# Convolution channels as 128 + 64 instead of 96 + 96, in an audio block of convolution, attention and mixture of experts

## Chip, cores and metric

The kernel runs on one core of a Trainium2 chip, in one launch, all in float32. The metric is the device time of that core in microseconds. Before the change three timed runs gave 682.45, 683.17 and 685.41 us, so the median is 683.17.

## What is computed

The input x has 8 batches of 750 positions with 192 channels. A batch passes three parts; only the first is changed:

```python
h = transpose(x, (0, 2, 1))                      # channels first
h = depthwise_conv(h, w_dw, taps=7, "SAME") + b_dw   # each channel by itself
h = einsum("od,bds->bos", w_pw, h) + b_pw        # pointwise: 192 x 192
h = relu(h)
h = max over pairs of positions                  # 750 -> 375 positions
y = real(fft2(h over positions and channels))
h = layernorm(y) * gamma + beta
```

Then follow linear attention with decay (12 heads of 16, three chunks of 125 positions), with a layer norm and a residual, and a mixture of 8 experts of which each token takes two (192 to 768 to 192). The 3000 tokens are sorted into tiles of 128 rows by expert and added back to the residual.

## The kernel before

The channels lie on partitions 0 to 95, in two halves of 96 that are `[96, 2, 756]` in `xT` (3 columns of zeros at each side of the 750 positions). For each batch the convolution part does this:

- SyncE loads x (`load_x`, line 486) with 125 partitions of positions and six rows each, 768 B a row. Batches 0 and 1 are loaded at the start, between the weights; later batches are loaded a whole step ahead.
- TensorE transposes it (`transpose_x`, line 1346): per channel half six transposes into two PSUM banks. ScalarE copies each bank to `xT` (`keep_xT`, line 681).
- ScalarE writes tap 0 with the bias (`first_tap`, line 690), VectorE adds taps 1 to 6 one after another in place (`tap`, line 1032), each on 96 x 750. The result is `conv`.
- TensorE multiplies by `w_pw` (`pointwise`, line 1358): four groups, two output halves by two time halves of 376 and 374 columns, each with two contractions over 96 channels. A matmul in float32 shows in the trace as two MATMUL instructions, a transpose as one. ScalarE takes each group out with the relu (line 707), VectorE takes the maximum of pairs (`pool_pairs`, line 1120).
- The Fourier transform is a product over channels (line 1369) and two over positions (line 1386). Layer norm statistics are VectorE's (line 968), the inverse deviation is four small GpSimd operations with a power (`inverse_std`, lines 577 to 582), and ScalarE applies it (line 792).

The batches run in a software pipeline. A step works on four of them at once: `x_` (transposes and taps), `a_` (last taps of half 1, pointwise, Fourier transform), `b` (attention up to the gate) and `c` (output product, residual, router, scatter of the rows). The function `run` of each engine is a handwritten list that fixes the order of that engine's work within a step. There are eight steps with an `x_` and eight with an `a_`; the first four are written out, four run in a loop, then three more. Engines wait for each other with semaphores, so an instruction that waits holds everything behind it on its engine.

PSUM banks go round in rings. Ring A with banks 0 and 1 serves the convolution and the Fourier transform: whoever writes a bank waits for the reader of the entry before it in that bank.

At the start TensorE runs products of the identity (`keep_clock`, line 1336), which serve nothing but its clock: 22 behind the transposes of the second x, once `w_pw` has landed, and 35 behind the transposes of the third.

After the pipeline comes a table of the expert tiles and 54 tiles of experts. In these, `up` contracts 128 channels (line 1654), and the remaining 64 as pairs on rows 0 to 63 and 64 to 127 of the array (line 1659).

## Time and profile before

| what | value |
|---|---|
| median of three runs | 683.17 us |
| the profiled execution | 681.71 us |
| its span, first to last instruction | 679.9 us |
| TensorE busy (PE) | 611.1 us, 90% |
| VectorE busy (DVE) | 379.9 us, 56% |
| ScalarE busy (ACT) | 287.1 us, 42% |
| GpSimd busy (POOL) | 256.2 us, 38% |
| mean granted TensorE clock | 0.959 of full speed |
| chain that ended last | TensorE 66%, VectorE 9%, GpSimd 8% of the span |

The share of busy time is a mean over a pipeline, where four engines work together, and an expert stage, where TensorE does nearly all. Matmuls are pipelined, so the busy time of TensorE overlaps itself a little at the borders of groups. In rows of the timeline a group starts at the first number and lasts the second; the brackets at its end say how long its engine was idle just before it and what ended that. "issue" is idle time in which the profile shows nothing that was waited for.

### The profile page before, as it was taken

To read this page: it belongs to the slowest core of one execution; us is meant where nothing else is said; L and a number is where in the kernel's file an instruction comes from. 1 tells how busy PE (TensorE), PEld (TensorE's weight loads), DVE (VectorE), ACT (ScalarE), POOL (GpSimd) and SP (SyncE) were. 2 spreads that over 40 slices of the span, in tenths; PEclk is the share of its full clock that TensorE was granted. 3 is DMA by queue.
4 is the path that set the end of the run, shared out by engine and by line. 5 is a ranking of instruction groups with operands and counts; after the bars stand their busy time and mean duration, and the time that the engine had idled before them with its cause. 6 is when DMAs were issued, how large, how long until landed. Compare 5 with 4: busy or idle time off the path is not lost.

```text
span 679.9 us, 15520 instructions
## 1 busy us (share of the span) xinstructions
PE 611.1 (90%) x4647; PEld 506.1 (74%) x4648; DVE 379.9 (56%) x1259; ACT 287.1 (42%) x691; POOL 256.2 (38%) x336
## 2 busy tenths in 40 slices
PE   3889899898989989889989789999999999999981
PEld 2776567675676757757657778999999999999981
DVE  2766588978878778774744333344343443444440
ACT  3357164361633517325250214554544545445440
POOL 2031233636436364361734141333343333433431
PEclk9989799998989979999899888999999999999996
DMA  3411522111011110010103842323323323233224
GB/s 122 130 33 36 205 84 79 47 52 41 17 42 46 51 45 18 1 46 17 49 17 105 251 117 45 57 44 51 48 48 54 47 49 53 44 53 47 48 31 147
DMA packets 38013, 42.79 MB, mean 63 GB/s; under 512 B 8877, under 2 KB 34789, under 8 KB 37804
## 3 DMA queue, kind: packets, MB, share of 16 engines
q0 software_dynamic: 14160, 16.53, 13.0%
q1 hardware_dynamic: 23100, 25.23, 12.7%
q10 hardware_dynamic: 720, 0.60, 0.3%
q8 instruction: 19, 0.31, 0.2%
q14 instruction: 14, 0.11, 0.1%
HBM read 27.17 MB, written 17.42 MB: 66 GB/s over the span
## 4 chain that ended last, share of the span: by engine, by line
PE 66%; DVE 9%; POOL 8%; issue 7%; DMA 4%; ACT 4%; SPq 1%; POOLq 0%; ACTq 0%; DVEq 0%
PE ps L1671 16%; PE ps L1654 11%; PE ps L1659 7%; PE ps L1427 6%; PE ps L1386 5%; PE ps L1453 4%; PE ps L1490 4%; POOL rstd L580 3%; PE ps L1358 2%; PE ps L1687 2%; POOL routed L606 2%; DVE wide L1032 2%; DVE stats L968 2%; DMA resid<-in_x 1%; DVE area L1032 1%
## 5 line engine op out<-in xcount | busy, mean ns | idle before, releaser
L1671 PE MATMUL ps<-w,wide 128*128 x648 | 116.8, 330 | 4.0 <-issue 1.9
L910 ACT ACTIVATE area<-store 128x1158 f32 x54 | 63.1, 1170 | 122.8 <-DVE wide L1299 122.1
L1671 PEld LDWEIGHTS ps<-w,wide 128*128 128x128 f32 x648 | 103.9, 190 | 9.8 <-issue 9.6
L648 POOL DMA_INDIRECT total<-wide,dest x54 | 84.3, 1560 | 25.0 <-issue 13.1
L1654 PE MATMUL ps<-wide,area 128*128 128x128 f32 x648 | 82.4, 278 | 0.0
L1654 PEld LDWEIGHTS ps<-wide,area 128*128 128x128 f32 x648 | 80.5, 194 | 0.1
L1316 DVE SCALAR_TENSOR_TENSOR wide<-ps,gate_of,x_area 128x192 f32<-128x192 f32 x54 | 22.6, 418 | 102.9 <-PE ps L1671 102.9
L577 POOL TENSOR_TENSOR minus<-fill,mv 125x3 f32<-125x3 f32 x32 | 12.4, 387 | 171.2 <-DVE mv L973 171.1
L362 POOL TENSOR_TENSOR idle<-idle 1x1 f32<-1x1 f32 x62 | 11.4, 183 | 167.7 <-DVE wide L1316 136.3
L1299 DVE TENSOR_SCALAR wide<-ps,area 128x128 f32<-128x128 f32 x162 | 46.9, 345 | 39.4 <-issue 35.4
L606 POOL DMA_INDIRECT routed<-x,slots x48 | 59.6, 1241 | 17.3 <-issue 17.3
L1032 DVE SCALAR_TENSOR_TENSOR area<-xT,w_dw,area 96x750 f32<-96x750 f32 x48 | 50.1, 1078 | 12.3 <-ACT area L690 11.8
L1104 DVE TENSOR_TENSOR store<-ps,decay 125x500 f32<-125x500 f32 x72 | 44.4, 672 | 19.6 <-PE ps L1453 19.4
L1032 DVE SCALAR_TENSOR_TENSOR wide<-xT,w_dw,wide 96x750 f32<-96x750 f32 x48 | 53.1, 1136 | 0.6 <-issue 0.2
L1659 PE MATMUL ps<-wide,area 64*128 64x128 f32 x648 | 50.7, 289 | 0.0
L928 ACT ACTIVATE wide<-ps,area 128x128 f32<-128x128 f32 x162 | 47.3, 367 | 5.3 <-PE ps L1659 5.3
L1659 PEld LDWEIGHTS ps<-wide,area 64*128 64x128 f32 x648 | 40.3, 187 | 6.6 <-issue 0.2
L1336 PE MATMUL ps<-ident 128*128 128x128 f32 x316 | 41.0, 296 | 0.0
L1453 PE MATMUL ps<-wide,kT 32*125 32x250 f32 x288 | 30.4, 434 | 11.5 <-ACT kT L754 6.1
L1336 PEld LDWEIGHTS ps<-ident 128*128 128x128 f32 x316 | 40.6, 213 | 0.1
L780 ACT ACTIVATE gate<-ps 96x375 f32<-96x375 f32 x16 | 7.7, 480 | 75.8 <-PE ps L1427 75.8
L580 POOL TENSOR_TENSOR rstd<-vp,half_neg 125x3 f32<-125x3 f32 x32 | 35.3, 1103 | 2.5
(167 smaller groups left out, 1061.7 us busy)
## 6 DMA issues: line engine op xcount, KB each, us to landing
x_area<-routed SPq DMA_DIRECT2D x54, 129.5 KB, 2.1
w<-in_w POOLq DMA_DIRECT2D x1, 4608.0 KB, 14.0
x_area<-in_x SPq DMA_DIRECT2D x7, 562.5 KB
store<-in_w SPq DMA_DIRECT2D x8, 384.0 KB, 4.8
total<-resid SPq DMA_DIRECT2D x8, 281.2 KB
out_rows<-total SPq DMA_DIRECT2D x1, 2250.0 KB, 9.1
store<-in_w SPq DMA_DIRECT2D x16, 96.0 KB, 5.4
total<-wide,dest POOLq DMA_INDIRECT x54, 3.5
```

Of the source, the lines that this page charges most:

```text
L580: nc.gpsimd.tensor_tensor(rstd[:, n], vp[:, n], half_neg[:, :], ALU.pow).then_inc(inv_done[n].sem, 1)
L606: nc.gpsimd.indirect_dma_start(routed, bass.IndirectOffsetOnAxis(ap=slots[:, k, i:i + 1], axis=0), x2[:, i, :], None).then_inc(scattered.s ...
L648: nc.gpsimd.indirect_dma_start(total, bass.IndirectOffsetOnAxis(ap=dest[p][:, 0:1], axis=0), yo[p][:, :], None, compute_op=ALU.add).then_i ...
L910: nc.scalar.activation(w1[p], store[:, ds(e, 1), :].rearrange("p o w -> p (o w)"), ACT.Copy).then_inc(w1_sb.sem, 1)
L928: last = nc.scalar.activation(hid[p][:, m], ps[2 + 2 * p][:, 128 * m:128 * (m + 1)], ACT.Relu, bias=w1[p][:, at:at + 1])
L1032: ins = nc.vector.scalar_tensor_tensor(conv[p][:, half], xT[p][:, half, k:k + S_IN], w_dw[:, half, k:k + 1], conv[p][:, half], ALU.mult, A ...
L1299: last = nc.vector.tensor_scalar(hid[p][:, FC // 2 + m], ps[3 + 2 * p][:, 128 * m:128 * (m + 1)], w1[p][:, at:at + 1], 0.0, ALU.add, ALU.max)
L1336: mm(ps[7][:, 0:128], ident[:, :], ident[:, :], start=True, stop=True, skip_group_check=True)
L1453: last = mm(bank("B", "sc", HP * i + q)[0:CH, 2 * CH * half:2 * CH * (half + 1)], kT[rows_q, half, CH * i:CH * (i + 1)], q_pair[rows_q, ha ...
L1654: mm(dst(u, m), w1[p][:, at:at + 128], xrT[p][:, 0, :], start=(m == 0), stop=False, skip_group_check=True)
L1659: last = mm(dst(u, m), w1[p][64 * u:64 * (u + 1), at:at + 128], xrT[p][64 * u:64 * (u + 1), 1, :], start=False, stop=True, skip_group_chec ...
L1671: last = mm(ps[6 + p][:, 0:D], hid[p][:, m, :], w2[:, ds(e, 1), m, :].rearrange("p o d -> p (o d)"), start=(m == 0), stop=(m == FC - 1))
```

## The change

The 192 channels now lie as 128 and 64. Part 0 has channels 0 to 127 on 128 partitions, 750 positions wide. Part 1 has channels 128 to 191 twice, on partitions 0 to 63 the first 376 positions, on 64 to 127 the other 374 (`xT_b`, 384 columns with its edges). So a tap is a pass over 128 x 750 for part 0 and one over 128 x 376 for part 1.

x is loaded in five DMAs: the 128 channels of all positions, and the 64 channels in four pieces into `x_pair`, in blocks of 96 positions. Part 0 is transposed as before by six transposes, of 128 columns now, part 1 by four from 96 positions. `keep_xT` copies three banks instead of four.

The pointwise product of one output half now covers both time halves: two contractions over 128 channels, and then two over 64 channels, the first time half on rows 0 to 63 of the array, the second on 64 to 127, each into its own bank. There are two events for it instead of four. The groups are now numbered output half first, `relu` follows that, and `pool_pairs` takes one output half at a time. Queries 0 and values 0 of batch `b` stand between the two products; on ScalarE `keep_q` 0 moves ahead of relu 2. The weights of the taps and of the product are split into four DMAs each by `split`, and those of the taps move from SyncE's queue to ScalarE's. GpSimd zeroes the edges of `x_pair` for the first two batches, and SyncE waits for that once.

```diff
-        w_dw = sb("w_dw", [HD, 2, K])
-        b_dw = sb("b_dw", [HD, 2])
-        w_pw = sb("w_pw", [HD, 2, D])
+        w_dw = sb("w_dw", [128, 2, K])
+        b_dw = sb("b_dw", [128, 2])
+        w_pw = sb("w_pw", [128, 2, D])
...
-        x_area = sb("x_area", [128, XT * D])
-        x_rows = x_area[0:CH, :].rearrange("p (t d) -> p t d", t=XT)
-        xT = [sb(f"xT_{p}", [HD, 2, S_IN + 2 * PAD]) for p in range(2)]
+        x_area = sb("x_area", [128, X_COLS])
+        xT = [sb(f"xT_{p}", [128, S_IN + 2 * PAD]) for p in range(2)]
+        xT_b = [sb(f"xT_b_{p}", [128, 4 * XB]) for p in range(2)]
 
         area = [sb(f"area_{p}", [128, 2 * S_IN]) for p in range(2)]
         wide = sb("wide", [128, 3 * F + 1024])
-        conv = [t[0:HD].rearrange("p (h s) -> p h s", h=2) for t in (area[0][:, 0:2 * S_IN], wide[:, 4 * S:4 * S + 2 * S_IN])]
+        CUT = 2 * POOL_CUT[0]
+        conv = [[t[:, 0:S_IN], t[:, S_IN:S_IN + CUT]] for t in (area[0][:, 0:2 * S_IN], wide[:, 4 * S:4 * S + 2 * S_IN])]
...
-        RING_A = ring([("xT", xT_sb, k, 1) for k in range(4)], [("pw", pw_sb, k, 0) for k in range(4)],
+        RING_A = ring([("xT", xT_sb, k, 1) for k in range(3)], (None, xT_sb, 1, 1), [("pw", pw_sb, k, 0) for k in range(4)],
...
+        def shifted(p, part, k):
+
+            return xT_b[p][:, k:k + CUT] if part else xT[p][:, k:k + S_IN]
...
+            return x_flat(b)[:, 0:XT * FULL].rearrange("p (t d) -> p t d", t=XT)
+
+        def x_pair(b):
+
+            return x_flat(b)[0:XB, XT * FULL:X_COLS].rearrange("p (t u c) -> p t u c", t=4, u=2)
+
+        def split(w, dst):
+
+            return [(dst[0:HD, 0], w[:, 0]), (dst[HD:FULL, 0], w[0:FULL - HD, 1])] + \
+                [(dst[64 * u:64 * (u + 1), 1], w[FULL - HD:HD, 1]) for u in range(2)]
...
-        consts_w = [(w_dw, a["w_dw"]), (b_dw, a["b_dw"])]
-        consts_p = [(w_pw, a["w_pw"]), (b_pw, a["b_pw"])]
+        consts_w = split(a["w_dw"], w_dw) + split(a["b_dw"].unsqueeze(2), b_dw[:, :].unsqueeze(2))
+        consts_p = split(a["w_pw"], w_pw) + [(b_pw[:, :], a["b_pw"])]
...
-                sp.dma_start(x_of(b), a["x"][ds(b, 1)].rearrange("o (t p) d -> p (o t) d", p=CH)
-                             ).then_inc(x_in[p].sem, 16)
+                x_b = a["x"][ds(b, 1)].rearrange("o s d -> (o s) d")
+                sp.dma_start(x_of(b), x_b[:, 0:FULL].rearrange("(t p) d -> p t d", p=CH)).then_inc(x_in[p].sem, 16)
+                if isinstance(b, int) and b == 0:
+                    sp.wait_ge(edges.sem, 1)
+                pair, rest = x_pair(b), x_b[:, FULL:D]
+                lo = CUT - PAD
+                sp.dma_start(pair[PAD:XB, 0, 0], rest[0:XB - PAD, :]).then_inc(xb_in[p].sem, 16)
+                sp.dma_start(pair[:, 1:4, 0], rest[XB - PAD:4 * XB - PAD, :].rearrange("(t p) c -> p t c", p=XB)
+                             ).then_inc(xb_in[p].sem, 16)
+                sp.dma_start(pair[:, 0:3, 1], rest[lo:lo + 3 * XB, :].rearrange("(t p) c -> p t c", p=XB)
+                             ).then_inc(xb_in[p].sem, 16)
+                sp.dma_start(pair[0:S_IN - lo - 3 * XB, 3, 1], rest[lo + 3 * XB:S_IN, :]).then_inc(xb_in[p].sem, 16)
 
             load_x(0, 0)
-            for dst, src in consts_w:
-                sp.dma_start(full(dst), src).then_inc(in_w.sem, 16)
             load_x(1, 1)
             for dst, src in consts_p:
...
+            for dst, src in consts_w:
+                act.dma_start(dst, src, allow_slow_non_contiguous=True).then_inc(in_w.sem, 16)
...
-            def keep_xT(b, half, u, p):
-
-                act.wait_ge(xT_ps.sem, xT_ps.count(b, 2 * half + u))
+            def keep_xT(b, part, u, p):
+
+                act.wait_ge(xT_ps.sem, xT_ps.count(b, 2 * part + u))
                 if begun(b - 2):
-                    act.wait_ge(conv_sb.sem, conv_sb.count(b - 2, half))
-                nc.scalar.activation(
-                    xT[p][:, half, PAD + S * u:PAD + S * (u + 1)], bank("A", "xT", 2 * half + u)[0:HD, 0:S],
-                    ACT.Copy).then_inc(xT_sb.sem, 1)
-
-            def first_tap(b, half, p):
-                act.wait_ge(xT_sb.sem, xT_sb.count(b, 2 * half + 1))
-                if half == 0:
+                    act.wait_ge(conv_sb.sem, conv_sb.count(b - 2, part))
+                n = 4 * XB if part else S
+                dst = xT_b[p][:, :] if part else xT[p][:, PAD + S * u:PAD + S * (u + 1)]
+                nc.scalar.activation(dst, bank("A", "xT", 2 * part + u)[:, 0:n], ACT.Copy).then_inc(xT_sb.sem, 1)
+
+            def first_tap(b, part, p):
+                act.wait_ge(xT_sb.sem, xT_sb.count(b, 1 + part))
+                if part == 0:
                     if begun(b - 2):
                         act.wait_ge(pw_ps.sem, pw_ps.count(b - 2))
-                nc.scalar.activation(conv[p][:, half], xT[p][:, half, 0:S_IN], ACT.Identity,
-                                     bias=b_dw[:, half:half + 1], scale=w_dw[:, half, 0:1]
+                nc.scalar.activation(conv[p][part], shifted(p, part, 0), ACT.Identity,
+                                     bias=b_dw[:, part:part + 1], scale=w_dw[:, part, 0:1]
                                      ).then_inc(tap0_sb.sem, 1)
...
-                u, half = divmod(g, 2)
-                lo, n = 2 * POOL_CUT[0] * u, 2 * POOL_CUT[u]
-                act.wait_ge(pw_ps.sem, pw_ps.count(b, g))
+                half, u = divmod(g, 2)
+                lo, n = CUT * u, 2 * POOL_CUT[u]
+                act.wait_ge(pw_ps.sem, pw_ps.count(b, half))
...
                 do(x_, keep_xT, 0, 1, p)
                 do(x_, first_tap, 0, p)
                 do(x_, keep_xT, 1, 0, p)
-                do(x_, keep_xT, 1, 1, p)
                 do(a_, relu, 0)
                 do(b, keep_xnT, 0)
                 do(b, keep_xnT, 1)
                 do(a_, relu, 1)
                 do(c, norm_o)
+                do(b, keep_q, 0)
                 do(a_, relu, 2)
-                do(b, keep_q, 0)
                 do(a_, relu, 3)
                 do(x_, first_tap, 1, p)
+                do(b, keep_v, 0)
                 do(b, keep_q, 1)
...
-                ins = nc.vector.scalar_tensor_tensor(conv[p][:, half], xT[p][:, half, k:k + S_IN],
-                                                     w_dw[:, half, k:k + 1], conv[p][:, half], ALU.mult, ALU.add)
+                    dve.wait_ge(tap_done[part].sem, tap_done[part].count(b, k - 2))
+                ins = nc.vector.scalar_tensor_tensor(conv[p][part], shifted(p, part, k), w_dw[:, part, k:k + 1],
+                                                     conv[p][part], ALU.mult, ALU.add)
...
-                v = pw[:, :, 2 * lo:2 * (lo + POOL_CUT[u])].rearrange("p h (s t) -> p h s t", t=2)
-                nc.vector.tensor_tensor(pooled[:, :, lo:lo + POOL_CUT[u]], v[:, :, :, 0], v[:, :, :, 1],
-                                        ALU.max).then_inc(pooled_sb.sem, 1)
+                v = pw[:, half, :].rearrange("p (s t) -> p s t", t=2)
+                nc.vector.tensor_tensor(pooled[:, half, :], v[:, :, 0], v[:, :, 1], ALU.max).then_inc(pooled_sb.sem, 1)
...
-            def transpose_x(b, half, p):
-                if half == 0:
+            def transpose_x(b, part, p):
+                if part == 0:
                     pe.wait_ge(x_in[p].sem, (b - p) * 8 + 16)
-                for u in range(2):
-                    g = 2 * half + u
+                else:
+                    pe.wait_ge(xb_in[p].sem, (b - p) * 32 + 64)
+                for g in ((2,) if part else (0, 1)):
                     if shared("A", "xT", g, b):
                         pe.wait_ge(*drained("A", "xT", g, b))
-                    for t in range(XT // 2):
-                        last = tr(bank("A", "xT", g)[0:HD, CH * t:CH * (t + 1)],
-                                  x_of(b)[:, XT // 2 * u + t, HD * half:HD * (half + 1)], ident[0:CH, 0:CH])
+                    if part:
+                        for t in range(4):
+                            last = tr(bank("A", "xT", g)[:, XB * t:XB * (t + 1)],
+                                      x_pair(b)[:, t].rearrange("p u c -> p (u c)"), ident[0:XB, 0:XB])
+                    else:
+                        for t in range(XT // 2):
+                            last = tr(bank("A", "xT", g)[:, CH * t:CH * (t + 1)],
+                                      x_of(b)[:, XT // 2 * g + t, :], ident[0:CH, 0:CH])
                     last.then_inc(xT_ps.sem, 1)
 
-            def pointwise(b, g, p):
-                if g == 0:
+            def pointwise(b, half, p):
+                if half == 0:
                     pe.wait_ge(conv_sb.sem, conv_sb.count(b))
-                u, half = divmod(g, 2)
-                lo, n = 2 * POOL_CUT[0] * u, 2 * POOL_CUT[u]
-                if shared("A", "pw", g, b):
-                    pe.wait_ge(*drained("A", "pw", g, b))
-                for k in range(2):
-                    last = mm(bank("A", "pw", g)[0:HD, 0:n], w_pw[:, k, HD * half:HD * (half + 1)],
-                              conv[p][:, k, lo:lo + n], start=(k == 0), stop=(k == 1))
+                cols = slice(HD * half, HD * (half + 1))
+
+                def dst(u):
+                    return bank("A", "pw", 2 * half + u)[0:HD, 0:2 * POOL_CUT[u]]
+                for u in range(2):
+                    if shared("A", "pw", 2 * half + u, b):
+                        pe.wait_ge(*drained("A", "pw", 2 * half + u, b))
+                    mm(dst(u), w_pw[:, 0, cols], conv[p][0][:, CUT * u:CUT * u + 2 * POOL_CUT[u]],
+                       start=True, stop=False, skip_group_check=True)
+                for u in range(2):
+                    rows_u = slice(64 * u, 64 * (u + 1))
+                    last = mm(dst(u), w_pw[rows_u, 1, cols], conv[p][1][rows_u, 0:2 * POOL_CUT[u]],
+                              start=False, stop=True, skip_group_check=True)
                 last.then_inc(pw_ps.sem, 1)
...
                 do(a_, pointwise, 0, 1 - p)
+                do(b, queries, 0)
+                do(b, values, 0)
                 do(a_, pointwise, 1, 1 - p)
-                do(a_, pointwise, 2, 1 - p)
-                do(b, queries, 0)
-                do(a_, pointwise, 3, 1 - p)
-                do(b, values, 0)
                 do(b, queries, 1)
```

On TensorE, in the first written-out step with all four batches, the list from the first transposes of x to the second queries (L1504 is the output product, L1397 the transposes of xn, L1405 the values) reads before:

```order
L1346 MATMUL ps<-ident,x_area 96x125 x6
L1504 MATMUL ps<-w_o,gated 125x192 x4
L1397 MATMUL ps<-ident,xn 96x125 x3
L1346 MATMUL ps<-ident,x_area 96x125 x6
L1504 MATMUL ps<-w_o,gated 125x192 x2
L1397 MATMUL ps<-ident,xn 96x125 x3
L1358 MATMUL ps<-area,w_pw 96x376 x4
L1358 MATMUL ps<-area,w_pw 96x374 x2
L1427 MATMUL ps<-xnT,w_q 96x375 x2
L1358 MATMUL ps<-area,w_pw 96x374 x2
L1405 MATMUL ps<-w_v,xnT 125x192 x2
```

and after, from the second transposes of x (L1383) on, with L1401 the contractions over 128 channels and L1405 now those over 64:

```order
L1383 MATMUL ps<-ident,x_area 128x96 x4
L1551 MATMUL ps<-w_o,gated 125x192 x2
L1444 MATMUL ps<-ident,xn 96x125 x3
L1401 MATMUL ps<-area,w_pw 96x376
L1401 MATMUL ps<-area,w_pw 96x374
L1405 MATMUL ps<-area,w_pw 96x376
L1405 MATMUL ps<-area,w_pw 96x374
L1474 MATMUL ps<-xnT,w_q 96x375 x2
L1452 MATMUL ps<-w_v,xnT 125x192 x2
L1401 MATMUL ps<-area,w_pw 96x376
L1401 MATMUL ps<-area,w_pw 96x374
L1405 MATMUL ps<-area,w_pw 96x376
```

Queries 0 stood behind three of four groups of the product and now stand behind the first half of it; the second transposes of x are four instead of six.

SyncE's queue at the start, from the first load of x to the first table of the Fourier transform, before:

```order
L486 DMA x_area<-in_x 125x6x192
L491 DMA w_dw<-in_w_dw 96x14
L491 DMA b_dw<-in_b_dw 96x2
L486 DMA resid<-in_x 125x6x192
L494 DMA w_pw<-in_w_pw 96x384
L494 DMA b_pw<-in_b_pw 96x2
L496 DMA dft_c<-in_dft_c 96x384
```

and after, up to the first piece of `w_pw`:

```order
L511 DMA x_area<-in_x 125x6x128
L516 DMA x_area<-in_x 93x64
L517 DMA x_area<-in_x 96x3x64
L519 DMA x_area<-in_x 96x3x64
L521 DMA x_area<-in_x 89x64
L511 DMA resid<-in_x 125x6x128
L516 DMA resid<-in_x 93x64
L517 DMA resid<-in_x 96x3x64
L519 DMA resid<-in_x 96x3x64
L521 DMA resid<-in_x 89x64
L526 DMA w_pw<-in_w_pw 96x192
```

Between the first x and the second there are now four more pieces of x instead of the weights of the taps, and the tables stand behind 15 DMAs instead of 6.

## Rows read from the trace of the kernel before

**Rows 1.** Windows by pipeline step: busy time per engine, clock, DMA share.

```profile
core 0: us, PE busy (x) PEld busy (x) DVE busy (x) ACT busy (x) POOL busy (x), PEclk, DMA share, GB/s
88.64:128.06 39.42, 37.15 (x287) 27.53 (x285) 32.71 (x94) 17.91 (x41) 17.84 (x22) 1.00 0.19 55
...
212.92:256.31 43.39, 39.98 (x288) 29.30 (x285) 33.74 (x94) 19.95 (x46) 22.10 (x29) 0.92 0.14 39
...
297.52:338.63 41.11, 37.46 (x276) 27.18 (x273) 24.90 (x85) 15.74 (x37) 17.22 (x28) 0.96 0.10 27
```

**Rows 2.** Timeline of TensorE in the steps from 212.92 and 256.31.

```profile
215.22 0.80 PE L1346 MATMUL ps<-ident,x_area 125*96 125x125 f32 x6
215.86 0.82 PE L1504 MATMUL ps<-w_o,gated 96*125 96x192 f32 x4
...
217.63 4.02 PE L1358 MATMUL ps<-wide,w_pw 96*96 96x376 f32 x12 [0.63 <-DVE wide L1032]
...
231.07 0.89 PE L1514 MATMUL ps<-ident,x 125*96 125x125 f32 x6 [0.48 <-ACT x L792]
...
259.25 0.82 PE L1504 MATMUL ps<-w_o,gated 96*125 96x192 f32 x4
```

**Rows 3.** Timeline of VectorE in the same two steps.

```profile
213.64 3.86 DVE L1032 SCALAR_TENSOR_TENSOR wide<-xT,w_dw,wide 96x750 f32<-96x750 f32 x3 [0.19 <-issue]
217.43 0.35 DVE L968 BATCH_NORM_STATS2 stats<-ps 125x6 f32<-125x192 f32 x1
...
221.13 0.55 DVE L1120 TENSOR_TENSOR store<-area 96x376 f32<-96x376 f32 x1 [0.55 <-ACT area L707]
...
260.12 0.36 DVE L968 BATCH_NORM_STATS2 stats<-ps 125x6 f32<-125x192 f32 x1 [0.30 <-issue]
```

**Rows 4.** Timeline of ScalarE in the step from 212.92.

```profile
219.64 0.84 ACT L715 ACTIVATE xnT<-ps 96x375 f32<-96x375 f32 x2
...
221.77 1.32 ACT L792 ACTIVATE o_ln<-ps,shift,rstd 125x192 f32<-125x192 f32 x3 [0.77 <-POOL shift L582]
```

**Rows 5.** The page's groups of taps: busy us, mean ns, idle before.

```profile
L1032 DVE SCALAR_TENSOR_TENSOR area<-xT,w_dw,area 96x750 f32<-96x750 f32 x48 | 50.1, 1078 | 12.3 <-ACT area L690 11.8
...
L1032 DVE SCALAR_TENSOR_TENSOR wide<-xT,w_dw,wide 96x750 f32<-96x750 f32 x48 | 53.1, 1136 | 0.6 <-issue 0.2
```

**Rows 6.** Chain of waits at the start: start, us, what.

```profile
4.37 10.15 DMA resid<-in_x
...
17.54 5.91 PE ps L1336 x44
23.48 5.28 PE ps L1358 x16
```

**Rows 7.** Chain of waits in the expert stage.

```profile
417.75 1.34 PE ps L1654 x12
419.09 0.87 PE ps L1659 x12
```

**Rows 8.** Timeline of TensorE and ScalarE in the step from 297.52.

```profile
302.14 4.03 PE L1358 MATMUL ps<-wide,w_pw 96*96 96x376 f32 x12 [1.30 <-DVE wide L1032]
...
312.14 1.44 ACT L792 ACTIVATE x<-resid,shift,rstd 125x192 f32<-125x192 f32 x3
...
314.95 0.81 PE L1514 MATMUL ps<-ident,x 125*96 125x125 f32 x6
```

**Rows 9.** Timeline of all engines at the start.

```profile
4.74 5.31 SPq L494 DMA_DIRECT2D w_pw<-in_w_pw  x1
...
11.93 11.50 DVE L1032 SCALAR_TENSOR_TENSOR area<-xT,w_dw,area 96x750 f32<-96x750 f32 x12 [11.80 <-ACT area L690]
...
39.87 1.41 PE L1346 MATMUL ps<-ident,x_area 125*96 125x125 f32 x6 [2.23 <-DMA x_area<-in_x]
```

**Rows 10.** Window in which only one x load runs: clock, DMA share, GB/s.

```profile
54.00:58.00 4.00, 1.00 0.34 116
```

**Rows 11.** Timeline of GpSimd in the steps from 212.92 and 297.52.

```profile
219.83 1.47 POOL L580 TENSOR_TENSOR rstd<-vp,half_neg 125x3 f32<-125x3 f32 x1
...
303.76 0.86 POOL L580 TENSOR_TENSOR rstd<-vp,half_neg 125x3 f32<-125x3 f32 x1
```

42 lines of the change are left out of this document (25 added, 17 removed).

## Prediction, made before the result was known

> **What bounds the kernel now.** I read the windows by pipeline step first, then TensorE's own timeline of one step, then VectorE's, ScalarE's and GpSimd's of the same stretch, and last the chain of waits of the first 50 us. The windows [rows 1] show that a full step of the convolution and attention pipeline lasts about 41 to 43 us and that TensorE is busy for 37 to 40 of them. VectorE is busy for 33. So TensorE is almost the bound, but not quite: it has small waits, and each is the end of a chain over other engines. The one that matters is the wait ahead of the transposes of x2. In the step that starts at 212.92 TensorE stands 0.48 us before line 1514 [rows 2]. Behind that wait lies one chain without slack: the last three taps of channel half 1 (213.64 to 217.50), the statistics of the attention output from 217.43 [rows 3], GpSimd's inverse deviation, norm_o on ScalarE at 221.77 [rows 4], the residual, a second inverse deviation, norm_x2 and TensorE at 231.07. From 217.43 to 231.07 are 13.6 us in which nothing of the change stands, unless GpSimd gets faster. The expert stage behind the pipeline is not touched, and it starts only when the last batch is through. So what the steps gain, the program gains.
>
> **The taps.** Before, 12 passes of VectorE on 96 x 750 per batch, 1078 and 1136 ns each [rows 5]. After, six on 128 x 750 and six on 128 x 376. A pass over 376 columns took 0.55 us [rows 3] (the pooling, with a stride), so I take 0.5 us a half tap. VectorE loses about 3 us of work per batch, 24 in all, but only the three taps ahead of the statistics are on the chain. They end 3 x 0.5 = 1.5 us earlier. The statistics then wait for the second output product instead, which ends at 215.86 + 0.82 = 216.68 [rows 2]. Ahead of it stands the second group of transposes of x, 0.80 us for six of 125 columns; four of 96 columns should take 4/6 x 96/125 of it, 0.41, so 0.39 less. The statistics can start at about 216.35 instead of 217.43, 1.05 us earlier. Of this ScalarE takes some back: the second relu now waits until a whole channel half is multiplied, and stands ahead of norm_o. I work it through below and keep 0.9.
>
> In the step of 256.31 the statistics start at 260.12, just as the output product (259.25 + 0.82) ends [rows 3, 2]: the taps are not last there, and only 0.35 us of transposes is won. The steps from 88.64 and 128.06 are of that kind as well. Two steps (170.83, 212.92) give 0.9 each, three give 0.3 each: 2.7 us.
>
> **The pointwise product.** Before, 16 passes of the array per batch, 5.28 us in the chain of waits [rows 6], so 330 ns each. After, 8 full ones, 2.64 us, and 8 that use 64 rows, two batches of columns on the two row halves. The nearest row is the expert stage, written in the same pattern: 12 full passes 1.34 us, 12 on 64 rows in pairs 0.87 us [rows 7], a ratio of 0.65; full overlap would be 0.5, none 1. By 0.65 the half passes cost 1.7 instead of 2.6, with longer passes maybe 1.5; the product takes 4.2. It saves 1.1 us of TensorE per batch; the bounds are 0 and 1.3.
>
> The Trainium skill (TensorEngine Tiling (Array Packing), Key Properties) says that changing the tiling mode drains the array. That speaks against the change, since the mode now changes four times per batch. The 0.87 us of rows 7 contain a change of mode in front and still lie under the 1.34, so here the drain is smaller than what the pairs give back; if each switch cost a further 0.1 us, the saving would be 0.7 instead of 1.1.
>
> **The new order on TensorE.** Queries 0 now stand right behind the first half's product. They need xnT, which ScalarE copies after relu 0, and relu 0 now needs all of that half's product (about 2.15 us instead of 1.3). In the step of 212.92: the product could start at about 217.05, behind the transposes and the last copy of xT, ending at 219.2; relu 0 and the two copies of xnT (0.84 us [rows 4]) end near 220.6, so TensorE stands about 1.1 us in a place where it does not stand now. Relu 1 ends at about 221.1, norm_o starts there instead of at about 220.7, where the chain would allow it: that is the loss that makes 1.05 into 0.9 or less. TensorE then arrives at the x2 transposes near 229.8 and x2 at 230.1. So in the full steps the chain and not TensorE sets the gain, and the whole saving of TensorE beyond 0.9 us becomes waiting. The pooled halves are ready before TensorE asks: relu 2 and 3 come at once after the second half, but queries 1 and keys 0 (2.5 us) now lie between.
>
> In the last step with a product (from 297.52) there is no x. TensorE waits 1.30 us for the taps before line 1358 and then never until the x2 transposes, while norm_x2 ends at 313.58, 1.4 us ahead of them [rows 8]. There 1.3 + 1.1 come off and about 0.65 goes into the new stand before the queries: 1.75 us. In the step that starts at about 50 us there is no x2 either; saving 1.1 plus 0.4 from one copy and two transposes less, minus 0.7 of the new stand, is 0.8.
>
> The steps together: 2.7 + 1.75 + 0.8 = 5.2 us.
>
> **The start.** Here the change adds work. The first chain is the load of the second x (4.37, 10.15 us to landing), its transposes, 5.91 us of clock-keeping products, and the first pointwise at 23.48 [rows 6]. The taps (11.50 us from 11.93 [rows 9]) end at 23.43, so they are not alone at the end: six full and six half taps would end near 20.7, but this is hidden behind the load. SyncE now issues 15 loads before the first DFT table instead of 6, and issues can block: that of w_pw stood 5.31 us [rows 9]. Each x load is one of 750 pieces of 512 B and four of 756 pieces of 256 B. The present load runs at 116 GB/s with a share of 0.34 of the DMA engines [rows 10], about 5 us. The bounds of the new one are the same 5 us (same bytes) and 10 us (twice the pieces at the same rate), or somewhat under 5 if the small parts run on idle engines. I take 1.5 us more per load, nearer to the bytes. Two loads make 3 us, of which the clock-keeping products pass everything on: pointwise near 26. But then the first product is 1.1 us shorter and the second x chain's taps are shorter, and the load of the third x (TensorE waited 2.23 us for it at 39.87 [rows 9]) hides some: its issue came only when SyncE had issued all constants, and blocked issues absorb part of nine more. Net at the start I take +0.7, with bounds -2 and +9. The weights of the taps now come as eight small loads on ScalarE's queue; if they push the taps by up to 2 us, that still lies inside the 2.7 us that the taps end earlier.
>
> The Trainium skill (DMA: Bandwidth & Descriptors, Why a DMA increments its semaphore by 16 and not by 1) says that a DMA from SyncE is split over the largest number up to 16 that divides the outer sizes of both sides. The trace agrees for 125 partitions: 0.34 of 16 engines is five. By the rule the pieces of 93 rows go to three engines and those of 89 rows to one, all of them engines that also carry the 125-partition part; the first engine then has 306 pieces instead of 150, which estimates to about 1.5 us more per load.
>
> **The sum.** -5.2 + 0.7 = -4.5 us. The profiled execution took 681.71 us (span 679.9), so it would be 677.2. The three timed runs had a median of 683.17, 1.5 above it; against that the forecast is 678.7.
>
> **Rivals.**
> A. TensorE's whole saving arrives. For this the x2 chain must shorten too. GpSimd's power takes 1.47 us beside VectorE's taps and 0.86 where there are none [rows 11]; shorter taps could free it. That could be worth up to 1.2 us per step. Then each of the five full steps gives 1.1 + 0.39 + 0.63 (the wait before line 1358) = 2.1, and the total is 5 x 2.1 + 1.75 + 0.8 - 0.7 = 12.4: 670.8. Against it: two whole taps still stand beside the first power and a mixture beside the second. Chance 0.18.
> B. The pairs do not overlap, or the new stand is longer than I worked out. The product costs 5.28 again, norm_o comes 0.6 us later, full steps give about 0.2, the last 0.5, the early one 0: -1.5 + 0.7, and in effect no change, 682.4. Against it stands the ratio of rows 7. Chance 0.17.
> C. Slower: the start. Both x loads run at the rate of pieces (+5 us each), the second x is complete at 24.5 instead of 14.5, and TensorE, which holds its transposes ahead of the first product, passes 9 us on. -5.2 + 9 = +3.8: 687.0. It decides from a loss of 5.2 us, when the second x lands after about 20 us. For it speaks the 5.31 us that one issue stood; against it that only a third of the DMA engines is at work. Chance 0.15.
> D. The granted clock. The step with a mean of 0.92 lasted 43.39 us, those with 0.96 about 41.2, the one at 1.00 lasted 39.42 [rows 1]: each stretch at 1.2 GHz costs about 1.7 us. The change moves TensorE's pauses, and such stretches may come or go by several. 0.08 for a result that this decides, either way.
> My forecast has 0.42, with a range of its own from 674 to 683.
>
> **How the numbers follow.** A measurement of this kernel tells about 0.5% from no change, 3.4 us: faster is below 679.8, slower above 686.6. Faster: 0.32 of the forecast, 0.18 of A, 0.03 of B, 0.04 of D: 0.57. Slower: 0.09 of C and 0.04 of the others: 0.13. The rest, 0.30, is the same. The range of 8 in 10 goes from A to C, 670 to 687.
>
> **What would show it.** The half taps near 0.5 us; four full and four half pointwise products in about 4.2 us; a new wait of TensorE of about 1 us before line 1474 on ScalarE's xnT; in full steps the wait before the x2 transposes still there, and steps about 0.3 to 0.9 us shorter at an equal clock; the first pointwise product between 23 and 27 us. The forecast is wrong if that x2 wait is gone (then A, or B where it went to the product), or if the first pointwise starts after 29 us.

## The result, and the profile after

The changed kernel is slower: 710.68 us, median of 4 runs (709.42 to 717.6), against 684.11 us for the kernel before in the same job (682.45 to 685.41, 4 runs). The ratio is 1.042, with a 95% interval of 1.0378 to 1.0462. The forecast was 678.7 with a range of 670 to 687, so it missed in sign and in size. Here and in the table of the experiments the medians count every run, while the ratios leave out disturbed ones, so the two can differ by some tenths of a per cent.

The two profiled executions differ by as much, 709.42 against 681.71 us, and all of the 27.7 us lies ahead of the expert stage. The first transposes of an expert tile stand at 435.6 instead of 407.9. What follows takes 273.8 us in both. These are the windows of the profile after by pipeline step (columns as in [rows 1]):

```profile
57.40:99.40 42.00, 35.40 (x238) 23.14 (x238) 22.59 (x49) 17.74 (x38) 10.96 (x14) 0.88 0.33 127
99.40:141.37 41.97, 37.68 (x285) 27.17 (x282) 29.97 (x94) 17.22 (x40) 19.84 (x24) 0.96 0.20 54
141.37:185.25 43.88, 38.01 (x285) 27.31 (x283) 30.89 (x94) 18.11 (x42) 22.63 (x27) 0.96 0.16 40
185.25:236.51 51.26, 45.50 (x285) 33.79 (x283) 30.92 (x94) 19.38 (x45) 24.33 (x29) 0.80 0.13 34
236.51:281.37 44.86, 39.23 (x285) 28.68 (x282) 30.08 (x94) 17.66 (x40) 21.14 (x25) 0.92 0.14 36
281.37:325.11 43.74, 37.98 (x285) 27.36 (x283) 30.85 (x94) 18.10 (x42) 23.25 (x27) 0.96 0.09 25
325.11:364.38 39.27, 35.58 (x275) 25.32 (x272) 23.59 (x85) 15.75 (x37) 15.87 (x26) 1.00 0.09 25
```

The five full steps are those from 99.40 to 325.11. The step of 141.37 ran at 0.96 of the clock and took 43.88 us. VectorE is busy less than before (30.89 against 33.74 us in [rows 1]) and the step is still longer. One step, from 185.25, ran at 0.80 and took 51.26.

Laid beside the kernel before by the same marks, the loss is this. All is in us:

| stretch | before | after | difference |
|---|---|---|---|
| start to the first transposes of xn | 50.65 | 59.10 | +8.45 |
| from there to the first full step | 37.99 | 40.30 | +2.3 |
| five full steps | 208.88 | 225.71 | +16.8 |
| the last step with a pointwise product | 41.11 | 39.27 | -1.8 |
| from there to the first expert tile | 69.3 | 71.2 | +1.9 |

The place of the loss in a full step is seen in GpSimd's timeline of the step from 141.37 in the kernel after:

```profile
153.83 0.19 POOL L613 TENSOR_TENSOR minus<-fill,mv 125x3 f32<-125x3 f32 x1 [4.76 <-DVE mv L1010]
153.98 0.20 POOL L614 TENSOR_TENSOR vp<-mv,eps 125x3 f32<-125x3 f32 x1
154.25 4.91 POOL L616 TENSOR_TENSOR rstd<-vp,half_neg 125x3 f32<-125x3 f32 x1
159.25 0.19 POOL L618 TENSOR_TENSOR shift<-minus,rstd 125x3 f32<-125x3 f32 x1
```

and in VectorE's in the same stretch:

```profile
154.14 0.55 DVE L1156 TENSOR_TENSOR store<-area 96x375 f32<-96x375 f32 x1 [0.39 <-ACT area L745]
154.60 0.99 DVE L1069 SCALAR_TENSOR_TENSOR area<-xT,w_dw,area 128x750 f32<-128x750 f32 x1
155.51 0.60 DVE L1069 SCALAR_TENSOR_TENSOR area<-xT_b,w_dw,area 128x376 f32<-128x376 f32 x1
156.04 0.99 DVE L1069 SCALAR_TENSOR_TENSOR area<-xT,w_dw,area 128x750 f32<-128x750 f32 x1
156.95 0.60 DVE L1069 SCALAR_TENSOR_TENSOR area<-xT_b,w_dw,area 128x376 f32<-128x376 f32 x1
157.47 0.99 DVE L1069 SCALAR_TENSOR_TENSOR area<-xT,w_dw,area 128x750 f32<-128x750 f32 x1
```

A power over 125 x 3 elements, which took 0.85 us where VectorE was idle, took 4.91. It began 0.11 us behind the pooling (line 1156) and just ahead of a run of five taps that follow each other without a gap (155.51 is earlier than 154.60 + 0.99: the next tap starts inside the last one's tail), and it ended at 159.16, 0.70 us after the last tap. This is the second power of the chain to x2. It repeats in four full steps (4.91, 4.97, 4.80 and 4.97 us). The first full step is different (GpSimd's timeline of after):

```profile
111.80 2.15 POOL L616 TENSOR_TENSOR rstd<-vp,half_neg 125x3 f32<-125x3 f32 x1
114.03 2.06 POOL L618 TENSOR_TENSOR shift<-minus,rstd 125x3 f32<-125x3 f32 x1
```

Its five taps run from 112.18 to 116.04, just as tight. The power came through inside the run, and it was the multiplication behind it (0.19 us elsewhere) that was held to the run's end. The kernel before has the second power at 1.49 us, beside a run of taps just as tight (GpSimd's and VectorE's timeline of the kernel before):

```profile
226.50 0.95 POOL L578 TENSOR_TENSOR vp<-mv,eps 125x3 f32<-125x3 f32 x1
227.52 1.49 POOL L580 TENSOR_TENSOR rstd<-vp,half_neg 125x3 f32<-125x3 f32 x1
...
226.40 3.72 DVE L1032 SCALAR_TENSOR_TENSOR area<-xT,w_dw,area 96x750 f32<-96x750 f32 x4
```

The page's groups of this line, of before and then of after, tell the same: 14.4 us more over the 32 powers.

```profile
L580 POOL TENSOR_TENSOR rstd<-vp,half_neg 125x3 f32<-125x3 f32 x32 | 35.3, 1103 | 2.5
```

```profile
L616 POOL TENSOR_TENSOR rstd<-vp,half_neg 125x3 f32<-125x3 f32 x32 | 49.7, 1553 | 2.5
```

TensorE's timeline of the same step of after shows the parts that came as forecast, and the wait that did not:

```profile
145.46 1.50 PE L1401 MATMUL ps<-wide,w_pw 128*96 128x376 f32 x4 [0.28 <-ACT xT_b L721]
146.89 0.87 PE L1405 MATMUL ps<-wide,w_pw 64*96 64x376 f32 x4
148.81 1.50 PE L1474 MATMUL ps<-xnT,w_q 96*96 96x375 f32 x4 [1.04 <-ACT xnT L753]
...
161.23 0.89 PE L1561 MATMUL ps<-ident,x 125*96 125x125 f32 x6 [2.26 <-ACT x L830]
```

Four passes over 128 channels take 1.50 us here, the four on 64 rows 0.87, in pairs. The new wait ahead of the queries is 1.04. The wait ahead of the x2 transposes is 2.26, where it was 0.48 [rows 2]. In the five full steps these waits are 1.06, 2.26, 2.17, 2.29 and 2.17, together 9.95 us, against at most 0.48 and 1.8 in sum before. So 8.2 of the 16.8 us are this wait itself. Most of the rest should be the clock's, though no run separates it: stretches at 1.2 GHz inside these five steps add up to 37.5 us after and 17.1 before, and the longest lies in the step of 51.26 us. TensorE's timeline there (after):

```profile
204.96 1.50 PE L1561 MATMUL ps<-ident,x 125*96 125x125 f32 x6 [2.17 <-ACT x L830]
206.25 3.94 PE L1433 MATMUL ps<-store 125*125 125x95 f32 x18
209.98 2.58 PE L1571 MATMUL ps<-w_r,x2T 96*125 96x8 f32 x12
```

Behind the wait of 2.17 us the granted clock is half, and 18 products of the DFT take 3.94 us; in the step of 141.37 the same 18 took 2.12 (161.95).

At the start (after), SyncE is late with the pointwise weights and everything behind them is later (timeline of all engines):

```profile
12.11 3.69 SPq L526 DMA_DIRECT2D w_pw<-in_w_pw  x4
15.84 0.58 SPq L526 DMA_DIRECT2D b_pw<-in_b_pw  x1
...
17.85 0.86 ACT L721 ACTIVATE xT<-ps 128x375 f32<-128x375 f32 x2 [5.00 <-DMA b_pw<-in_b_pw]
18.48 0.87 PE L1383 MATMUL ps<-ident,resid 96*128 96x96 f32 x4 [2.82 <-ACT xT L721]
...
26.23 1.42 PE L1401 MATMUL ps<-area,w_pw 128*96 128x376 f32 x4
...
33.20 3.51 PE L1416 MATMUL ps<-dft_c,store 96*125 96x192 f32 x12 [1.76 <-DVE store L1156]
37.13 7.88 PE L1433 MATMUL ps<-store 125*125 125x95 f32 x36 [0.42 <-ACT store L775]
```

The first pointwise product stands at 26.23 instead of 23.48 [rows 6]. The first transposes of the second x don't start late (14.15; the load before had landed at 14.52 [rows 6]), but ScalarE waits with its first copy until the weights are there. Of the 2.75 us some 1.8 are the wait for the weights: the 44 clock-keeping passes start at 19.15 instead of 17.34. The rest is that they take 7.25 instead of 6.12 us, and in the runs below their length changes from 5.8 to 7.8 without an edit to them. Then TensorE is at 1.2 GHz from 33.9 to 51.0 us; the DFT took 3.51 and 7.88 us there and 2.19 and 4.17 before. That makes 8.45 out of 2.75.

### The profile page after: what moved, and what is told of

It is laid out like the page before. It is cut to its first block, busy times and chain, and to the rows that moved or that the text cites. A ratio compares the mean times of both kernels' runs of the same rounds, so it can differ in the third digit from the quotient of the medians.

```text
span 707.6 us, 15547 instructions
## 1 busy us (share of the span) xinstructions
PE 621.6 (88%) x4631; PEld 511.8 (72%) x4632; DVE 357.2 (50%) x1259; ACT 281.4 (40%) x683; POOL 266.6 (38%) x340
## 3 DMA queue, kind: packets, MB, share of 16 engines
HBM read 27.24 MB, written 17.42 MB: 63 GB/s over the span
## 4 chain that ended last, share of the span: by engine, by line
PE 67%; POOL 8%; issue 7%; DVE 7%; ACT 5%; DMA 2%; SPq 2%; POOLq 0%; ACTq 0%; DVEq 0%
PE ps L1716 15%; PE ps L1699 10%; PE ps L1704 7%; PE ps L1433 6%; PE ps L1474 6%; POOL rstd L616 4%; PE ps L1537 4%; PE ps L1500 4%; PE ps L1401 2%; PE ps L1732 2%; POOL routed L642 2%; PE ps L1571 1%; PE ps L1405 1%; ACT o_ln L830 1%; PE ps L1533 1%
## 5 line engine op out<-in xcount | busy, mean ns | idle before, releaser
L1334 DVE TENSOR_SCALAR wide<-ps,area 128x128 f32<-128x128 f32 x162 | 46.9, 345 | 39.4 <-issue 35.4
L642 POOL DMA_INDIRECT routed<-x,slots x48 | 59.1, 1232 | 17.4 <-issue 17.4
L1141 DVE TENSOR_TENSOR store<-ps,decay 125x500 f32<-125x500 f32 x72 | 44.4, 671 | 20.0 <-PE ps L1500 19.9
L616 POOL TENSOR_TENSOR rstd<-vp,half_neg 125x3 f32<-125x3 f32 x32 | 49.7, 1553 | 2.5
L1704 PEld LDWEIGHTS ps<-wide,area 64*128 64x128 f32 x648 | 40.5, 187 | 6.6 <-issue 0.2
L1433 PE MATMUL ps<-store 125*125 125x97 f32 (+1 forms) x288 | 42.4, 315 | 0.4 <-ACT store L775 0.4
L1371 PE MATMUL ps<-ident 128*128 128x128 f32 x316 | 42.5, 303 | 0.0
L1371 PEld LDWEIGHTS ps<-ident 128*128 128x128 f32 x316 | 42.1, 219 | 0.1
L1433 PEld LDWEIGHTS ps<-store 125*125 125x125 f32 x288 | 41.0, 229 | 0.9 <-ACT store L775 0.9
## 6 DMA issues: line engine op xcount, KB each, us to landing
w<-in_w POOLq DMA_DIRECT2D x1, 4608.0 KB, 14.4
```

What stands on the lines that cost most here:

```text
L616: nc.gpsimd.tensor_tensor(rstd[:, n], vp[:, n], half_neg[:, :], ALU.pow).then_inc(inv_done[n].sem, 1)
L642: nc.gpsimd.indirect_dma_start(routed, bass.IndirectOffsetOnAxis(ap=slots[:, k, i:i + 1], axis=0), x2[:, i, :], None).then_inc(scattered.s ...
L1334: last = nc.vector.tensor_scalar(hid[p][:, FC // 2 + m], ps[3 + 2 * p][:, 128 * m:128 * (m + 1)], w1[p][:, at:at + 1], 0.0, ALU.add, ALU.max)
L1371: mm(ps[7][:, 0:128], ident[:, :], ident[:, :], start=True, stop=True, skip_group_check=True)
L1433: last = mm(bank("A", name)[0:CH, n * j:n * (j + 1)], w[:, t, CH * j:CH * (j + 1)], chan[:, t, lo:lo + n], start=(t == 0), stop=(t == NC_ ...
L1704: last = mm(dst(u, m), w1[p][64 * u:64 * (u + 1), at:at + 128], xrT[p][64 * u:64 * (u + 1), 1, :], start=False, stop=True, skip_group_chec ...
```

## The experiments

Ratios are to the kernel before, run on the same chip.

| run | median us | ratio (95%) | second power of a full step, us | full steps, us (most, or range) |
|---|---|---|---|---|
| after | 710.68 | 1.042 (1.0378 to 1.0462) | 4.80 to 4.97, one 2.15 | 42.0 to 44.9, one 51.3 |
| e1 taps chained | 690.51 | 1.0086 (1.0028 to 1.0144) | 1.96 to 2.10 | 39.5 to 45.9 |
| e2 taps held | 690.46 | 1.0096 (1.0047 to 1.0145) | 1.14 to 1.20 | 41.3 |
| e3 w_pw on ScalarE's queue | 709.26 | 1.0389 (1.0344 to 1.0434) | 4.80 to 4.97, one 2.15 | 43.2 to 51.4 |
| e4 before, half taps | 678.18 | one run | 1.09, 1.10 | 41.0 |
| e5 after, taps on 96 | 688.87 | 0.9986 (0.9943 to 1.0029) | 1.14 to 1.20 | 41.3 |
| e6 before, taps on 128 | 731.49 | 1.0704 (1.0647 to 1.0761) | 0.85, the subtraction ahead 4.96, 4.97 | 48.7 to 53.5 |
| e7 chained, w_pw | 687.09 | 1.0013 (0.9971 to 1.0054) | 2.04 to 2.10 | 41.3 |
| e8 held, w_pw | 688.64 | 1.003 (0.9982 to 1.0077) | 1.06 to 1.19 | 39.4 to 45.9 |
| e9 after, 14 fillers | 706.10 | 1.0329 (1.0275 to 1.0383) | 4.91, 4.96, one 2.14 | 44.4 |
| e10 held, old order | 690.08 | 1.0074 (1.004 to 1.0108) | 0.85 | 39.5 to 42.9 |
| e11 held, start filler | 691.13 | 1.0143 (1.0086 to 1.0199) | 1.14 to 1.19 | 41.3 |
| e12 four mends | 690.31 | 1.0017 (0.999 to 1.0045) | 0.85 | 39.5 to 43.2 |
| e13 after, 8 fillers | 702.62 | 1.029 (1.0227 to 1.0353) | 4.80 to 4.91, one 2.14 | 41.2 to 46.5 |
| e14 held, xnT first | 684.81 | 1.0025 (0.9991 to 1.0058) | 0.85 | 41.1 |
| e15 e14 and w_pw | 682.89 | 0.9978 (0.9942 to 1.0013) | 0.85 | 41.0 |
| e16 chained, xnT first | 687.73 | 1.002 (0.9978 to 1.0063) | 1.45 | 41.3 |
| e17 e15 again | 683.16 | 0.9997 (0.9965 to 1.0029) | 0.85 | 41.1 |

**What shuts GpSimd out.** First theory: the taps without a gap between them. e1 reorders VectorE's last five taps so that each needs the one before it, e2 lets VectorE wait for GpSimd's power:

```diff
                 do(x_, tap, 0, 3, p)
-                do(x_, tap, 1, 1, p)
                 do(x_, tap, 0, 4, p)
-                do(x_, tap, 1, 2, p)
                 do(x_, tap, 0, 5, p)
+                do(x_, tap, 1, 1, p)
+                do(x_, tap, 1, 2, p)
```

> The changed kernel with one edit on VectorE: behind the second pooling the taps stand as 3, 4, 5 of part 0 and then 1, 2 of part 1 instead of alternately. Each then waits for the one before it, which leaves a gap of some 0.03 us. Theory P (GpSimd's power is kept out by taps that follow each other without a gap): the power in the x2 chain falls from about 4.9 us to 1.5 in the four steps where it was long, the x2 wait of TensorE from 2.2 us to 0.5 or less, the kernel gains 4 x 1.5 to 2.2 us, plus up to 8 us of half clock that goes with it: 695 to 703 us. Rival theory C (the slow clock comes by itself and the power is hidden): the power falls, the time does not move by more than 3 us from 710.

```diff
+                do(c, let_pool)          # dve.wait_ge(crstd_sb.sem, crstd_sb.count(c, 1))
                 do(x_, tap, 0, 3, p)
```

> The changed kernel with VectorE made to wait for the second inverse deviation of batch c before it starts the taps behind the second pooling; order unchanged. Theory P: the power takes 0.9 us, the x2 chain is 4 us shorter than in the changed kernel and 0.6 shorter than in the kernel before; TensorE's x2 wait is gone; the taps end about 1.5 us later, which nobody waits for. Time as with the chained taps or 2 to 6 us below them: 690 to 700 us. Theory C: within 3 us of 710. If VectorE's late taps are what counts instead, it is slower than the chained taps.

Both took about 20 of the 26.6 us away, 690.51 and 690.46 us, e1 more than its range of 695 to 703 allowed. GpSimd's timeline of e1 and VectorE's beside it:

```profile
142.36 2.05 POOL L616 TENSOR_TENSOR rstd<-vp,half_neg 125x3 f32<-125x3 f32 x1
...
142.71 3.99 DVE L1069 SCALAR_TENSOR_TENSOR area<-xT,w_dw,area 128x750 f32<-128x750 f32 x3
```

The power now ends at 144.41, inside the run of taps and not behind it: three dependent taps take 3.99 us where three of them took 3.07 at the start of the kernel after (11.89). GpSimd got in between the first two, and the third lasts 1.93 us beside GpSimd's next instructions. So the shutting-out is real and is most of the loss. But it does not say why the kernel before, whose taps have no gaps either, was spared. Two things differ there: its taps are all of one length, and they use 96 partitions.

e4 gives the kernel before the mixture of lengths (taps of channel half 1 on 376 columns; the rest of their columns is left out):

```diff
-  nc.vector.scalar_tensor_tensor(conv[p][:, half], xT[p][:, half, k:k + S_IN], ...
+  n = 376 if half else S_IN
+  nc.vector.scalar_tensor_tensor(conv[p][:, half, 0:n], xT[p][:, half, k:k + n], ...
```

> The kernel before, with the six taps of VectorE on channel half 1 cut to 376 of 750 columns (it leaves out the rest of these taps' work), all on 96 partitions. Theory P1 (it is the mix of long and short taps that keeps GpSimd out): the power of the x2 chain rises from 1.49 to 3 to 5 us in the full steps, and the kernel is slower than before in spite of less work. Rival P2 (it is the 128 partitions): the power stays at 1.5 us and the kernel is 2 to 6 us faster than 683.

GpSimd's timeline of e4, beside five taps in 4.76 us:

```profile
143.07 1.10 POOL L580 TENSOR_TENSOR rstd<-vp,half_neg 125x3 f32<-125x3 f32 x1
...
141.95 4.76 DVE L1033 SCALAR_TENSOR_TENSOR area<-xT,w_dw,area 96x750 f32<-96x750 f32 x5
```

The power gets in at once. The lengths are not the cause; that leaves the partitions. e5 and e6 try this in both directions. e5 is the changed kernel with its taps on 96 of 128 partitions (taps 1 to 6 of the other 32 are left out), e6 the kernel before with its taps on 128, 32 of them zeros:

```diff
-  nc.vector.scalar_tensor_tensor(conv[p][part], shifted(p, part, k), w_dw[:, part, k:k + 1], ...
+  nc.vector.scalar_tensor_tensor(conv[p][part][0:XB], shifted(p, part, k)[0:XB], w_dw[0:XB, part, k:k + 1], ...
```

> The changed kernel with VectorE's taps on 96 of the 128 partitions, in the same order; it leaves out taps 1 to 8 of 32 channel rows, everything else is as it was. Theory P2 (GpSimd is shut out by back-to-back taps only where these span 128 partitions): the power in the chain to x2 takes 1.1 to 1.5 us in place of 4.8 to 4.97, the full steps fall to 41 to 42 us, and the time to about 688 (685 to 693), the same as with the taps chained or held. Rival (what matters is that the taps alternate between two tensors, or their instruction mix, not the partitions): the power still takes 4.8 us or more and the time stays at 706 to 712.

```diff
-        xT = [sb(f"xT_{p}", [HD, 2, S_IN + 2 * PAD]) for p in range(2)]
-        conv = [t[0:HD].rearrange("p (h s) -> p h s", h=2) for t in ...
+        xT = [sb(f"xT_{p}", [128, 2, S_IN + 2 * PAD]) for p in range(2)]
+        conv = [t[0:128].rearrange("p (h s) -> p h s", h=2) for t in ...
... (and the memsets of the 32 rows at the start)
```

> The kernel before with all convolution taps on 128 partitions, 32 of them holding zeros; nothing else is changed but some memsets on GpSimd ahead of the first transposes (2 to 4 us at the start). Theory P2: the power in the chain to x2 grows from 1.1 to 1.5 us to 3 us or more, to the end of the run of back-to-back taps, the full steps from about 41.7 to 44 us or more, and the time to 700 to 715. Rival (layout of the new kernel, such as its short taps or other buffers, is needed): power and steps as before, time 684 to 690, the start alone being later.

Both came out for the partitions. e5, GpSimd and VectorE:

```profile
186.30 1.20 POOL L616 TENSOR_TENSOR rstd<-vp,half_neg 125x3 f32<-125x3 f32 x1
...
186.71 0.99 DVE L1069 SCALAR_TENSOR_TENSOR wide<-xT,w_dw,wide 96x750 f32<-96x750 f32 x1
187.62 0.60 DVE L1069 SCALAR_TENSOR_TENSOR wide<-xT_b,w_dw,wide 96x376 f32<-96x376 f32 x1
188.14 0.99 DVE L1069 SCALAR_TENSOR_TENSOR wide<-xT,w_dw,wide 96x750 f32<-96x750 f32 x1
```

e6, GpSimd and VectorE:

```profile
151.98 4.96 POOL L582 TENSOR_TENSOR minus<-fill,mv 125x3 f32<-125x3 f32 x1 [4.39 <-DVE mv L978]
...
157.18 0.85 POOL L585 TENSOR_TENSOR rstd<-vp,half_neg 125x3 f32<-125x3 f32 x1
...
152.25 4.63 DVE L1037 SCALAR_TENSOR_TENSOR area<-xT,w_dw,area 128x750 f32<-128x750 f32 x5
```

In e5 the order and the lengths of the taps are those of the changed kernel, and each takes as long; only 32 partitions are missing, and the power is 1.20. In e6 nothing of the new layout is in the kernel but the partition count, and a plain subtraction of 125 x 3 elements that elsewhere takes 0.19 us lasts 4.96, until 0.06 us behind the five taps. So it is not the power's doing. Nor is it a fixed property of 128 partitions that GpSimd waits for the end of the run. The power of the first full step came through in 2.15 us (in after, e3, e9 and e13), and in e2, where five tight taps on 128 partitions follow the hold, an operation of GpSimd on 96 x 500 elements that starts inside the run takes 1.44 us instead of 1.15, and it is a tap that grows, from 0.60 to 1.51 us. The partitions decide here whether the long hold can happen; what lets GpSimd through in these cases, and why 128 differ from 96, no run shows. e6 was slower than the changed kernel and than its range of 700 to 715, 731.49: its five taps are all long, its waits ahead of the x2 transposes are 3.27 to 3.64 us, and in the windows of e6 a full step ran at a clock of 0.80:

```profile
139.63:191.21 51.58, 45.64 (x287) 35.08 (x284) 31.41 (x94) 19.35 (x44) 22.78 (x27) 0.80 0.12 33
```

The Trainium skill (SBUF — State Buffer, Summary: rules for kernel authors) says that a GpSimd instruction that reads SBUF and a VectorE one with two SBUF inputs exclude each other, and that the second to issue is blocked until the first has finished. The trace agrees for the first blocker: the power was issued 0.11 us behind the pooling, which has two SBUF inputs too. In e5 that is its whole wait; it ends at 187.50, 0.71 us behind the pooling, while the first tap (186.71) already runs at its usual length. In the kernel before and in e4 it starts inside the run and gets through at the next boundary (1.09 to 1.49 us). On 128 partitions it was held over five taps that were all issued after it, and there the measurement decides.

**How much of it is the clock.** e9 and e13 fill the wait ahead of the x2 transposes with 14 and with 8 of the idle products that the kernel uses elsewhere:

```diff
+                if c is not None and b is not None:
+                    keep_clock(14)       # 8 in e13
                 do(c, transpose_x2, 0)
```

> The changed kernel with 14 idle products of TensorE (the ones it uses elsewhere to stay busy, about 0.13 us each at full clock) ahead of the transposes of x2 in the full steps: they lie in the wait of 2.2 us that GpSimd's late power leaves. Theory C (the five waits of 2.2 us against 0.5 cost some 9 us by themselves, and most of the other 10 us lost between the first transposes of xn and the first expert tile come from the clock that falls behind the idle stretch): the power stays at 4.8 to 4.97, the waits move into the fillers, fewer half-clock stretches stand in the steps, and the time is 695 to 705. Rival (the clock falls whether or not this wait is filled): 707 to 713, half-clock stretches as before.

> The changed kernel with 8 idle products (1.9 us, by 3.29 us for 14 in the run before) in the wait of 2.26 us ahead of the transposes of x2 in the full steps. Theory C (the clock that falls behind this wait costs part of the loss): the wait falls to 0.4 us, no step has a half-clock stretch of 13.7 us, undisturbed steps take 43.5 to 43.9 us, and the time is 698 to 704. Rival (the clock doesn't follow this wait): 707 to 713.

Fourteen products are 28 passes; they took 3.29 us and overshot the wait of 2.26, and the step rose to 44.4 us. With eight the wait is 0.38 to 0.52 us and the full steps take 41.2, 46.5, 44.6, 44.6 and 41.9 us: the two short ones have no half clock in them, the three others a stretch of 6.8 us each. What both lost were the long stretches: no full step of theirs was over 46.5 us, while after and e3 each have one of 51.3 or 51.4. The medians, 706.10 and 702.62, lie 5 and 8 us under the 710.68. e13 lies in the range of theory C, e9 lies between the two ranges, and the steps are not the 43.5 to 43.9 that were expected. So theory C is borne out in part. How much of the 27 us is the clock behind this wait stays open: the start was early in both profiles by 6.2 and 6.5 us (xn at 52.9 and 52.6), which no edit of theirs explains. Against that, their products also stand in the last step with a pointwise product, where there was no wait to fill, and it took 43.7 and 44.5 us instead of 39.3 (40.6 in e3, with the same 3.4 us at half clock). Filling the wait only trims the loss, since the chain over GpSimd is as long as it was.

**The start.** e3 moves the five loads of the pointwise constants from SyncE to ScalarE's queue:

```diff
-            for dst, src in consts_p:
-                sp.dma_start(dst, src).then_inc(in_p.sem, 16)
+            for dst, src in consts_p:        # behind consts_w, on ScalarE
+                act.dma_start(dst, src).then_inc(in_p.sem, 16)
```

> The changed kernel with the five loads of w_pw and b_pw issued from ScalarE's queue behind those of the taps' weights, not from SyncE's behind the second x. Theory S (the start is late because these loads wait for ten issues of x, and ScalarE's copies of the second x wait for them): the first copy of the second x at about 15.5 us instead of 17.85, the first pointwise 2 to 3 us earlier than 26.23, total 2 to 4 us less, and up to 5 more if the slow clock of 34.8 to 51.9 goes with it. Rival (the second x itself is late, by its small pieces on few DMA engines): first pointwise stays within 0.7 us of 26.2.

The first pointwise came at 24.07 instead of 26.23 and the transposes of xn at 53.6 instead of 59.1, so theory S holds for the first pointwise. Behind the weights stands a second wait: TensorE's last four transposes of the second x wait in e3 for its small pieces, landed at 16.68, where the whole load before had landed at 14.52. The other runs bound what the edit is worth. The clock-keeping passes start at 17.2 to 17.5 us in the six kernels that have it and at 18.5 to 19.2 in the ten with the changed start as it was, so it brings 1 to 2 us; the first pointwise spreads over 23.45 to 24.51 and over 24.71 to 26.36. The 5.5 us up to xn are not the edit's: e1 and e5 reach xn at 53.0 without it. At the end 709.26 was left, 1.4 less than 710.68 and less of a gain than the 2 to 4 us of theory S. The waits of the steps stood as before, with a step of 51.38 and 27.3 us at half clock from 379. (The slow clock of 34.8 to 51.9 in the expectation is the stretch from 33.9 to 51.0.) e7 and e8 put the same edit on the chained and the held taps:

> The changed kernel with the last five taps ordered so that each depends on the one before it (power then 2.05 us) and the pointwise weights issued from ScalarE's queue (first pointwise 2.3 us earlier). If the two losses add (chain 17 to 20 us in all, start about 2 to 5), the time is 684 to 688, ratio 1.000 to 1.006. If the start's gain is lost again in the second step (as it was with the weights alone), 690, ratio 1.009.

> The changed kernel with VectorE held ahead of the five taps until GpSimd's power is done (power then 1.15 us) and the pointwise weights issued from ScalarE's queue. If the two losses add, 684 to 688, ratio 1.000 to 1.006; if not, 690, ratio 1.009. A step of 41.2 as in the run with the hold alone is expected, and the first transposes of xn at 53 in place of 58.

They reached 687.09, inside its range, and 688.64, just outside. Their ratios, 1.0013 and 1.003, are lower than those of e1 and e2, 1.0086 and 1.0096, but the intervals overlap. Neither differs measurably from the kernel before. e11 puts 13 idle products into the stand of 1.76 us ahead of the first DFT:

```diff
                     pe.wait_ge(in_a.sem, in_a.count(0))
+                    keep_clock(13)
```

> The taps held, and 13 idle products of TensorE in the wait of 1.76 us ahead of the first DFT over the channels. Theory (the half clock in 34 to 45 us follows the idle time at the start): the stretch shrinks to 3.4 us, the first transposes of xn stand at 53 in place of 58, and the time is 685 to 688. Rival (that idle time is not what decides): xn at 58 and 690.

In its profile the stretch at half clock is 3.4 us, as expected, and xn stands at 55.3, between the 53 of the theory and the 58 of the rival, but its time is 691.13, no better than e2. Why not is open, and one thing warns against reading it closely: the start is not the same from one execution to the next. e1, e2 and e5 have the same instructions up to the first transposes of xn, except for how far VectorE's taps reach, and these stood at 52.96, 58.45 and 53.05 us, after's at 59.10. The late ones have 10.2 and 17.1 us at half clock from 34 us on, the early ones 3.4 us at 42. The changed start cost 2.3 us or 8, and it goes with the clock which.

**Where the gain of the products went.** Even with the shutting-out gone, the kernels only equal the one before. From the first transposes of xn to those of the last step (289.67 us before) e5 took 288.34, e2 288.61 and e1 288.76: 0.9 to 1.3 us of gain where 5.2 were forecast. e10 gives the held kernel the old order on TensorE (both halves of the product, then queries and values) and the old place of the queries' copy on ScalarE:

> The taps held as in the run with the hold alone, and the order of before on TensorE (both halves of the pointwise product ahead of the queries and values) and ScalarE (queries' copy behind the third relu). Theory O (the new wait of 1.05 us before the queries is real loss: with 2.3 us of pointwise in front of them the copies of xnT are done): the wait before the queries falls to 0 to 0.3 us, the steady step from 41.2 to 40.2 to 40.6 us, and the time to 685 (682 to 688). Rival (the step is set elsewhere, by the chain to x2 or by the x transposes that wait for other engines, so the wait only moves): step 41.0 or more, time 688 to 691.

Its step is 41.41 us. TensorE's timeline of e10 shows that the wait moved into the product:

```profile
186.00 1.50 PE L1405 MATMUL ps<-area,w_pw 128*96 128x376 f32 x4 [0.17 <-ACT xT_b L721]
...
188.98 0.87 PE L1405 MATMUL ps<-area,w_pw 128*96 128x376 f32 x2 [0.67 <-ACT area L745]
190.18 0.87 PE L1405 MATMUL ps<-area,w_pw 128*96 128x374 f32 x2 [0.33 <-ACT area L745]
```

The second half needs its banks drained by ScalarE's relu, and the first half is now done all at once; 0.67 + 0.33 replace 1.13. The rival was right there. e12 joins that order with the other mends:

> All four mends together: taps held, the order of before on TensorE and ScalarE, 13 idle products ahead of the first DFT, pointwise weights issued from ScalarE's queue. If they add: first pointwise at 23.5 to 24, first xn at 51 to 53, steps of 40.2 to 40.6, time 679 to 683, ratio 0.993 to 0.998. If the step is set elsewhere: 684 to 688.

690.31 us, ratio 1.0017: outside both ranges, and nothing won over e7 or e8. e14 takes the wait away at its cause. ScalarE copies xnT ahead of the first relu and not behind it:

```diff
-                do(a_, relu, 0)
                 do(b, keep_xnT, 0)
                 do(b, keep_xnT, 1)
+                do(a_, relu, 0)
                 do(a_, relu, 1)
```

> The taps held, and ScalarE copies xnT ahead of the first relu in place of behind it. Theory Q (the wait of 1.1 us ahead of the queries, where ScalarE sits behind the first relu, gave back what the paired products save): the wait goes, the step falls from 41.3 to 40.2 to 40.5 us, the time from 690.5 to 683 (681 to 686). Rival (another chain sets the step at 41.2): the wait only moves, 688 to 691.

> As e14, and the pointwise weights issued from ScalarE's queue. Theory Q, if the start's 2.3 us add: 679 to 684, faster than before or the same as it. Rival: 687 to 690, as without the early copies.

> The taps chained in place of held (power 2.05 us), and xnT copied ahead of the first relu. Theory Q: 682 to 686, ratio 1.000 (0.996 to 1.004), steps of 40.2 to 40.6. Rival: 688 to 691, steps of 41.2.

The wait ahead of the queries is gone in all three. In e16 it only moved, to 0.8 to 1.1 us ahead of the x2 transposes, where its power takes 1.45 us and not 0.85, and its steps stay at 41.3 us. In e14 and e15 no full step has either wait; TensorE's timeline of e15 runs on from the product into the queries.

```profile
175.31 1.42 PE L1405 MATMUL ps<-area,w_pw 128*96 128x376 f32 x4
176.66 0.87 PE L1409 MATMUL ps<-area,w_pw 64*96 64x376 f32 x4
177.46 1.50 PE L1478 MATMUL ps<-xnT,w_q 96*96 96x375 f32 x4
```

But the step fell by 0.2 us and not by 1. The windows of a full step of e5 (with the wait) and of e15 (without it) show where it went:

```profile
173.54:214.80 41.26, 37.68 (x286) 27.24 (x283) 31.79 (x94) 18.25 (x42) 19.42 (x27) 0.96 0.16 41
```

```profile
171.66:212.70 41.04, 38.75 (x285) 28.08 (x282) 29.81 (x94) 18.58 (x43) 18.48 (x27) 0.92 0.16 41
```

TensorE is idle for 1.3 us less and busy for 1.1 us more with the same instructions, at a clock of 0.92 instead of 0.96. The stretch at half clock is 6.8 us in each full step of e15 and 3.4 in four of the five of e5. In these steps the gain was paid back by the clock: in all five full steps of e15 and in four of e14. The first full step of e14 has no half clock, like that of e2, and there the wait is won in full, 38.20 instead of 39.37 us. Why the clock falls for longer where TensorE waits less was not tested. The totals are 684.81, 682.89 and 687.73 us. The first two lie in the ranges of theory Q, though the steps didn't fall to 40.2 to 40.5 as it says. e15 was the best, so it was run once more:

> The kernel of e15 once more (taps held, xnT copied ahead of the first relu, pointwise weights issued from ScalarE's queue), with more rounds, since its first ratio, 0.9978 with an interval of 0.9942 to 1.0013, does not tell a gain from none. If it is a gain: ratio 0.995 to 0.999 with an interval below 1. If the mended change is worth nothing: an interval that holds 1.

It gave 683.16 us, ratio 0.9997. The mended kernel equals the kernel before, and none beats it measurably.

The profiles show more than the totals. From the first transposes of xn to those of the last step, 289.67 us before, e14 took 285.20, e15 282.98 and e17 285.17: 4.5 to 6.7 us less, about the 5.2 of the forecast. In e14 and e17 this is lost again outside: they are 4.45 and 2.78 us later at the first xn, and need 3.1 and 2.8 us more from the last xn to the first expert tile, with 23.9 us at half clock there against 10.2 before. e15's profile lacks the second loss, and at 677.96 us it is the fastest of its ten runs. How much of the 4.5 to 6.7 us belongs to the new layout is open: the hold shortens the chain over GpSimd too, and the kernel before was not run with it.

## Why the prediction was wrong

- **The pairs** overlap, a little less than forecast. The product takes 2.2 to 2.3 us per channel half, so 4.4 to 4.6 us against 4.2 forecast and 5.28 before: 0.7 to 0.9 us saved instead of 1.1. Rival B is out.
- **The half taps** take 0.60 us each and 0.52 from start to start, close to the 0.5. The statistics start 3.54 us into the step of 141.37 instead of 4.51 [rows 3]: 0.97 earlier, against 1.05 forecast.
- **The new stand** ahead of the queries is 1.04 to 1.14 us, forecast about 1.1.
- **The last step with a product** gained 1.84 us, forecast 1.75. It has no third batch's taps, hence no run of them beside the power. But the number is luck: the step ran wholly at full clock after and had 3.4 us at half clock before. In e2 and e3, with 3.4 us at half clock, it took 40.55 and 40.57 us, 0.55 less than before. The step from the first xn on, forecast 0.8 shorter, was 0.5 longer in e5 (38.46 instead of 37.99) with the same 6.8 us at half clock as before.
- **The step that failed** is the sentence that from 217.43 to 231.07 "are 13.6 us in which nothing of the change stands, unless GpSimd gets faster". The change stood there: the taps of the next batch run beside both inverse deviations, and they went from 96 to 128 partitions. The second power grew from 1.49 to 4.91 us, 3.42 more, and the two small operations ahead of it shrank by 0.96, so the chain grew by about 2.5. With 0.97 won at its head that makes 1.5, and the x2 transposes do come 1.7 us later in the step (19.86 instead of 18.15 us from its start). GpSimd was considered in rival A, but only in one direction: shorter taps would free it. I had the rows that showed the power to depend on VectorE, 1.47 against 0.86 us [rows 11], and bounded its price from one side only. The kernel before has a power of 2.33 us at 46.44, begun 0.11 us behind one VectorE instruction of 1.72 us on 125 partitions: it too ended behind it. No row showed it held over several; five taps in a row, 4 us, would have been the bound, and 3.4 us over five steps reaches 678.7 + 17, or 696, as an estimate. Neither of the two signs that the prediction named for being wrong appeared: the x2 wait didn't go but grew, and the first pointwise came before 29 us.
- **The start** was forecast at +0.7 and was +8.45 in the profile. The first pointwise near 26 was right (26.23). What failed is the "net": of the 2.75 us at the first pointwise nothing came back by xn, and 5.7 us were added, with 17.1 us at 1.2 GHz against 3.4 before. In e1 and e5, with the same start, it was +2.3 and +2.4. The near hit of 26 is in part luck. The second x is complete about 2.2 us later (e3), not 3, and that isn't what counted: what TensorE and ScalarE waited for last were the weights, issued behind ten loads of x. Of the 2.75 us, 1 to 2 are this (e3 and the five other kernels with its edit), the rest are longer clock-keeping passes. With the weights out of the way the clock-keeping passes start at 17.42, as before (17.34). Rival C had the place, with another mechanism; its 9 us are near the 8.45 of this profile only by way of the clock. (The four small pieces of an x load are 758 rows, not 756.)
- **The clock** (rival D, 0.08) was weighed as noise of either sign. It is tied to the waits here: inside the full steps, stretches of 13.7 us at half clock stood only behind waits of 2.2 us and longer: in one step of after, in one of e3 and in every one of e6. Only one of the four steps of after with such a wait has one, and why is open. In after the waits explain 8.2 of the 16.8 us, and the clock probably most of the rest.
- **The value of the gain itself** didn't reach the total. Without the shutting-out the steps gain about 1 us together, not 5.2 (e2, e5), since the stand ahead of the queries takes the product's gain. Where the stand is removed too (e14, e15, e17), they gain 4.5 to 6.7 us in spite of longer half-clock stretches, but the totals equal the one before.

## What to carry to other kernels

Before filling up partitions on VectorE, look at what GpSimd does beside these instructions: a short GpSimd operation on a critical chain that starts ahead of a run of back-to-back VectorE instructions on 128 partitions can last as long as the run. Let VectorE wait for it or order the run so that each instruction needs the last one; here one reordering gave back 20 of 27 us. Price a shared resource in both directions. A wait on TensorE can cost more than its length: here waits of 8.2 us more went with a loss of 16.8 in the full steps. And removing one can bring less, as in the steps of e15. Before taking the time up to some mark from one profile, look how far kernels with the same instructions spread there.

## What was not expected of the hardware

- A GpSimd power beside back-to-back taps: 1.09 to 1.49 us on 96 partitions, 4.80 to 4.97 on 128 with five taps; a plain subtraction just as long (0.85 and 0.19 alone). With dependent taps on 128 partitions: 1.96 to 2.10. But tight runs on 128 also let GpSimd through at times: a power of 2.15 in the first full step, and 1.44 instead of 1.15 us for an operation on 96 x 500 in e2.
- A wait removed from TensorE (1.1 us a step) came back as 3.4 us more at half clock in most full steps, which cost 1.1 us of busy time, so the step stayed at 41.0. In the one without half clock it was won in full (38.20 instead of 39.37 us).
- Nearly the same instructions at the start gave 53 or 58 to 59 us to the same point, with 3.4 or 10.2 to 17.1 us at half clock.
